# Attention with a second, transposed score product and sums of exponentials from a ones product

## What was changed

The exponential no longer comes from the first scores. After the first score product, VectorE still takes the maxima and ScalarE or VectorE the any-flags; per chunk, these become two rows (high and low part of half the negated maximum, with a large negative number where the row is void), are transposed on TensorE ("M"), and are copied by DMA under the 96 rows of parts. A second score product with keys on the partitions takes 98 rows and subtracts the maximum in the product. ScalarE takes its exponential from PSUM straight into the transposed buffer, GpSimd multiplies it by the exponential of the bias ("SC"), and a product with ones makes the sums beside the output ("O"). Division now follows the product with v. The product with ones replaces the row sums, and the transposes of probabilities go. At the start, the broadcast of three vectors by TensorE ("B") becomes a DMA, and TensorE runs 16 and 5 spare bf16 products before its first steps. All the step lists are rearranged.

```diff
-                elif kind == "EX":
-                    k = step[1]
...
-                        ins = act.activation(heads[g].prob[:, k % PROB_BUFS, i, :], heads[g].neg_t[:, k % 2, i, :], ACT.Exp,
-                                             bias=heads[g].neg_max[:, col:col + 1], scale=-1.0,
-                                             accum_out=heads[g].row_sum[:, col:col + 1])
...
 (ScalarE, P)
-                    act.activation(heads[g].prob_t[:, chunk_place(g, c), :, 2 * pr:2 * pr + 2, qb * P:(qb + 1) * P],
-                                   banks[BANK[g, *step]][:, :].rearrange("p (a b m) -> p a b m", a=NB, b=2), ACT.Copy)\
+                    act.activation(heads[g].prob_t[:, chunk_place(g, c), b, 2 * pr:2 * pr + 2, :],
+                                   banks[BANK[g, *step]][:, :].rearrange("p (a m) -> p a m", a=2), ACT.Exp, scale=2.0)\
                         .then_inc(pT_free.sem(g), 1)
 (TensorE)
+            def keep_busy(tile, times):
+                for _ in range(times):
+                    pe.matmul(tile[:, 0:NODES], ones[:, 0:P], ones[:, :], start=True, stop=True)
-                if kind == "B":
-                    i = step[1]
-                    pe.wait_ge(row_loaded, 16)
-                    pe.matmul(tile[:, 0:H], ones[0:1, :], vecs[0:1, i, :], start=True, stop=True).then_inc(row_full, 1)
+                    if step == ("T", 0, 0) and g == 0:
+                        keep_busy(tile, BUSY["T"])
+                        pe.wait_ge(consts, 7)
...
+                elif kind == "M":
+                    c = step[1]
+                    pe.wait_ge(max_chain.sem(g), max_chain.at(g, MAX_STEPS * c + 4))
+                    for b in range(NB):
+                        parts = heads[g].max_parts[:, b, :, :].rearrange("p a h -> p (a h)").bitcast(F32)
+                        ins = pe.transpose(tile[0:EXTRA_ROWS * HPC, b * P:(b + 1) * P], parts, ident[:, :])
+                    ins.then_inc(max_chain.sem(g), 1)
                 elif kind == "P":
...
+                    if k % PPC == 0:
+                        pe.wait_ge(spread[c % 2].sem(g), rows_spread(g, c))
+                    stack = heads[g].qk_stack[0:SPREAD_ROWS + EXTRA_ROWS]
+                    for i in range(2):
+                        head = 2 * pr + i
+                        ins = pe.matmul(tile[:, i * NODES:(i + 1) * NODES], stack[:, c % 2, head, 1, b * P:(b + 1) * P],
+                                        stack[:, c % 2, head, 0, :], start=True, stop=True)
+                    ins.then_inc(pT_full.sem(g), 1)
+                elif kind == "O":
...
+                    pe.wait_ge(prob_ready.sem(g), prob_ready.at(g, PPC * (c + 1)))
+                    sum_cols = slice(NODES + cols.start, NODES + cols.stop)
                     for b in range(NB):
-                        for i in range(2):
-                            col = (2 * b + i) * P
-                            ins = pe.transpose(tile[:, col:col + P], heads[g].prob[:, k % PROB_BUFS, i, b * P:(b + 1) * P],
-                                               ident[:, :])
-                    ins.then_inc(pT_full.sem(g), 1)
+                        for i in range(HPC):
+                            pe.matmul(tile[i * D:(i + 1) * D, sum_cols], one_rows[:, 0:D],
+                                      heads[g].prob_t[:, chunk_place(g, c), b, i, cols], start=b == 0, stop=b == NB - 1)
                     for b in range(NB):
                         for i in range(HPC):
                             head = HPC * c + i
                             ins = pe.matmul(tile[i * D:(i + 1) * D, cols], heads[g].v[:, b, head * D:(head + 1) * D],
                                             heads[g].prob_t[:, chunk_place(g, c), b, i, cols], start=b == 0, stop=b == NB - 1)
                     ins.then_inc(out_full.sem(g), 1)
 (VectorE: R and RS, the reciprocal and the any-flag of a pair, go; O)
+                    dve.tensor_scalar(sums, sums, TINY, None, ALU.max).then_inc(inv_ready.sem(g), 1)
...
+                    dve.reciprocal(sums, sums).then_inc(inv_ready.sem(g), 1)
...
+                    dve.tensor_tensor(heads[g].o_raw[:, c, cols], tile[:, cols], sums, ALU.mult)\
+                        .then_inc(out_free.sem(g), 1)
 (SyncE)
+            def spread_rows(g, c):
+                sp.wait_ge(max_chain.sem(g), max_chain.at(g, MAX_STEPS * (c + 1)))
+                sp.dma_start(heads[g].qk_stack[SPREAD_ROWS:SPREAD_ROWS + EXTRA_ROWS, c % 2, :, 0, :].bitcast(F32),
+                             heads[g].max_rows[0:EXTRA_ROWS * HPC, :].bitcast(F32)).then_inc(spread[c % 2].sem(g), 16)
```

More of the change, by code:

```diff
@@ L78 @@
 EARLY = 3
-WARM = 0
+BUSY = {"T": 16, "G": 5}
 SPREAD = ((0, 2), (1, 2), (0, 3))
-SPREAD_DMAS = len(SPREAD)
-SPREAD_ROWS = D * SPREAD_DMAS
+SPREAD_ROWS = D * len(SPREAD)
+EXTRA_ROWS = 2
+SPREAD_DMAS = len(SPREAD) + 1
+EDGE_DMAS = 4
+MAX_STEPS = 6
+NO_ROW = -30000.0
+TINY = 1e-30
 ALIGN = 32
@@ L345, in head_rooms @@
             b.prob_t = arena.cut("prob_t", CHUNK_BUFS, NB, HPC, NODES)
-            b.prob = arena.cut("prob", PROB_BUFS, 2, NODES)
             b.neg_t = arena.cut("neg_t", 2, 2, NODES)
+            plain = Arena(arena.name, arena.end)
+            b.sums, b.o_raw = (plain.cut(n, KC, NODES) for n in ("sums", "o_raw"))
             b.oT_hi, b.oT_lo = (arena.cut(n, KC, NODES, dt=F32R) for n in ("oT_hi", "oT_lo"))
@@ L357, in head_inputs @@
             b.v = arena.cut("v", NB, H)
+            b.edge = arena.cut("edge", NB, NODES)
+            b.max_parts = arena.cut("max_parts", NB, EXTRA_ROWS, HPC, dt=F32R)
+            b.max_rows = arena.cut("max_rows", NODES, dt=F32R)
             b.unused = arena.cut("unused", 2, NODES, dt=BF16)
-            b.neg_max, b.any_t, b.row_sum = (arena.cut(n, 2 * PAIRS) for n in ("neg_max", "any_t", "row_sum"))
-            b.inv_sum = b.row_scale = b.row_sum
+            b.neg_max, b.any_t = (arena.cut(n, 2 * PAIRS) for n in ("neg_max", "any_t"))
+            b.no_row, b.row_bias = (arena.cut(n, 2 * PPC) for n in ("no_row", "row_bias"))
             b.c_mv, b.c_var = arena.cut("c_mv", NB, 2), arena.cut("c_var", NB)
@@ L386, in build @@
         b_v, b_o = vecs[:, 6, :], vecs[:, 7, :]
-        ident, ones = always.cut("ident", P), always.cut("ones", P)
+        ident, ones = always.cut("ident", P), always.cut("ones", NODES, dt=BF16)
+        one_rows = always.cut("one_rows", NODES)
         power = always.cut("power", 2, NB)
@@ L396, in build @@
         head_a = head_rooms(rooms)
-        gnn_b = gnn_buffers(Arena("layers_b", always.end))
+        layers_b = Arena("layers_b", always.end)
+        gnn_b = gnn_buffers(layers_b)
+        rooms.end = max(rooms.end, layers_b.end)
         head_a = head_inputs(head_a, rooms, c_norm_a)
@@ L414, in build @@
         banks = [ctx.enter_context(nc.psum_tensor(f"ps_bank{i}", [P, 512], F32)) for i in range(8)]
-        row_loaded = ctx.enter_context(nc.semaphore("row_loaded"))
-        row_full = ctx.enter_context(nc.semaphore("row_full"))
-        row_ready = ctx.enter_context(nc.semaphore("row_ready"))
-        vec_loaded = ctx.enter_context(nc.semaphore("vec_loaded"))
+        vec_loaded = [ctx.enter_context(nc.semaphore(f"vec_loaded{i}")) for i in range(2)]
         weight_loaded = [ctx.enter_context(nc.semaphore(f"weight_loaded_{k}_{c}")) for k, c in PARTS]
@@ L472, in build, with parts_spread, rows_spread @@
         spread = [Count("spread0", 2 * SPREAD_DMAS, HEAD_LANES, 16), Count("spread1", SPREAD_DMAS, HEAD_LANES, 16)]
+        def parts_spread(g, c):
+            return spread[c % 2].at(g, SPREAD_DMAS * (c // 2) + len(SPREAD))
+        def rows_spread(g, c):
+            return spread[c % 2].at(g, SPREAD_DMAS * (c // 2 + 1))
         score_full = Count("score_full", PAIRS, HEAD_LANES)
@@ L475, in build @@
         any_ready = {engine: Count(f"any_ready_{engine}", PAIRS, HEAD_LANES) for engine in ("act", "dve")}
-        exp_ready = Count("exp_ready", PAIRS, HEAD_LANES)
-        inv_ready = Count("inv_ready", PAIRS, HEAD_LANES)
-        scale_ready = Count("scale_ready", PAIRS, HEAD_LANES)
-        prob_ready = {engine: Count(f"prob_ready_{engine}", PAIRS, HEAD_LANES) for engine in ("act", "pool")}
+        edge_loaded = Count("edge_loaded", EDGE_DMAS, HEAD_LANES, 16)
+        edge_ready = Count("edge_ready", 1, HEAD_LANES)
+        max_chain = Count("max_chain", MAX_STEPS * KC, HEAD_LANES)
+        prob_ready = Count("prob_ready", PAIRS, HEAD_LANES)
+        sum_ready = Count("sum_ready", KC, HEAD_LANES)
+        inv_ready = Count("inv_ready", 2 * KC, HEAD_LANES)
         pT_full = Count("pT_full", PAIRS, HEAD_LANES)
@@ L482, in build @@
         out_hi = Count("out_hi", KC, HEAD_LANES)
+        out_split = Count("out_split", KC, HEAD_LANES)
         def tile_index(kind, i):
@@ L558, in stack_parts, with load_edge @@
                 pairs = (0, 2 * PPC - PAIRS, PPC)[c]
-                if score_full.due(g, pairs):
-                    sp.wait_ge(score_full.sem(g), score_full.at(g, pairs))
```

(189 more changed lines are left out.)

78 lines of the change are left out of this document (23 added, 55 removed), and 261 rows, old and new, of tables (GPSIMD_ORDER, SCALAR_ORDER, TENSOR_ORDER, VECTOR_ORDER).

## What the kernel has to compute

```python
h = jnp.maximum(_layernorm(x, axis=-1), 0.0)
x = x + _L0_gnn_ref(h, adj, ...)     # 2 layers of masked bilinear attention, plus layer norm
h = jnp.maximum(_layernorm(x, axis=-1), 0.0)
x = x + _L1_gnn_ref(h, adj, adj, Wq, Wk, Wv, bv, Wo, bo)
...
# _L1_gnn_ref: 12 heads of 32, 256 nodes, hidden 384
q, k, v = (x @ Wq.T), (x @ Wk.T), (x @ Wv.T + bv)        # split into heads
bias = (spatial_encoding + edge_encoding)[:, None]       # here adj + adj
scores = jnp.einsum('bqhd,bkhd->bhqk', q, k) * scale + bias
row_nonzero = jnp.any(scores != 0, axis=-1, keepdims=True)
scores = jnp.where(row_nonzero, scores, -jnp.inf)
p = jnp.nan_to_num(jax.nn.softmax(scores, axis=-1))
out = jnp.einsum('bhqk,bkhd->bqhd', p, v).reshape(b, n, h)
return out @ Wo.T + bo
```

## Baseline

| what | value |
|---|---|
| time, median of 3 | 247.35 us (247.31 to 247.47) |
| profiled execution: its own time, span of the slowest core | 249.21 us, 247.3 us |
| spans of the 8 cores | 244.7 to 247.3 us |
| PE busy | 234.7 us, 95% |
| DVE busy | 201.7 us, 82% |
| ACT busy | 154.8 us, 63% |
| POOL busy | 128.4 us, 52% |
| granted TensorE clock, core 3 | 1.00 in every stretch |
| ACT, exponential of one head, 128x256 | 506 ns, and 195 ns to read the sum |
| ACT, copy of a transposed pair, 128x512 | 586 ns |
| ACT, absolute sum of one head, 128x256 | 408 ns, and 192 ns to read the sum |
| DVE, absolute maximum of a pair, 128x512 | 675 ns |
| DVE, reciprocal; multiplication by the any-flag, of a pair | 157 ns; 183 ns |
| POOL, scaling of a pair, 128x512 | 1040 ns |
| DMA, spread of query and key parts, from issue to landing | 4.1 us |

### Its profile

How to read it: one execution, slowest core, us unless ns; L and a number is a source line. 1 busy time by engine, 2 the same in 40 slices (tenths; PEclk the granted TensorE clock), 3 DMA queues, 4 the chain that set the end, 5 groups by cost and what they waited for, 6 DMA issues and landing times.

```text
span 247.3 us, 5299 instructions; the slowest of 8 cores (244.7 to 247.3 us)
## 1 busy us (share of the span) xinstructions
PE 234.7 (95%) x1750; PEld 219.0 (89%) x1750; DVE 201.7 (82%) x647; ACT 154.8 (63%) x461; POOL 128.4 (52%) x172
## 2 busy tenths in 40 slices
PE   2899998999999999999999999999999999799995
PEld 0399997999999999999999989898898888796783
DVE  3557489988997696898988988997988889889972
ACT  2354480653222614118676599987987999989980
POOL 2231893385226639217348373358548364857650
PEclk9999999999999999999999999999999999999999
DMA  6999910003800000032800506800516756407102
GB/s 162 279 315 319 287 62 1 3 1 92 213 6 3 0 1 3 0 92 70 201 0 4 127 4 152 195 18 0 127 36 138 174 123 135 129 1 194 64 26 104
DMA packets 15676, 23.86 MB, mean 97 GB/s; under 512 B 1185, under 2 KB 12449, under 8 KB 15650
## 3 DMA queue, kind: packets, MB, share of 16 engines
q1 hardware_dynamic: 15648, 23.53, 36.0%
q10 hardware_dynamic: 2, 0.00, 0.0%
HBM read 12.52 MB, written 1.57 MB: 57 GB/s over the span
## 4 chain that ended last, share of the span: by engine, by line
PE 76%; DMA 8%; DVE 8%; issue 3%; SPq 3%; ACT 1%; POOL 1%; DVEq 0%; ACTq 0%
PE ps_bank L1069 51%; PE ps_bank L1213 7%; PE ps_bank L1165 5%; PE ps_bank L1202 4%; PE ps_bank L1234 4%; DMA heads_a_qk_stack<-heads_a_qk_parts 3%; DMA always_residual<-in_x 3%; SPq L562 2%; PE ps_bank L1121 2%; DMA heads_b_qk_stack<-heads_b_qk_parts 2%; PE ps_bank L1243 1%; PE ps_bank L1172 1%; DVE always_pre_stats L852 1%; DVE heads_b_neg_t L1015 1%; DVE layers_a_g_lo L933 1%
## 5 line engine op out<-in xcount | busy, mean ns | idle before, releaser
L702 POOL TENSOR_TENSOR heads_a_prob<-heads_a_prob,heads_a_row_sum 128x512 f32<-128x512 f32 x31 | 32.2, 1040 | 31.8 <-DVE heads_a_row_sum L1037 31.6
L796 ACT ACTIVATE heads_a_prob<-heads_a_neg_t,heads_a_neg_max 128x256 f32<-128x256 f32 x72 | 36.0, 506 | 4.2 <-PE ps_bank L1213 3.4
L1015 DVE CUSTOM_DVE_ANT_0 heads_a_neg_t<-ps_bank,heads_a_adj_c 128x256 f32<-128x256 f32 x72 | 27.5, 417 | 3.4 <-PE ps_bank L1202 2.6
L754 ACT ACTIVATE layers_a_g_hi<-ps_bank 128x512 fp32r<-128x512 f32 x18 | 10.7, 597 | 18.3 <-PE ps_bank L1069 18.3
L1213 PE MATMUL ps_bank<-always_ident,heads_a_prob 128*128 128x128 f32 x144 | 21.5, 273 | 0.8 <-POOL heads_a_prob L702 0.8
L828 ACT ACTIVATE heads_a_prob_t<-ps_bank 128x512 f32<-128x512 f32 x36 | 20.0, 586 | 0.4 <-PE ps_bank L1213 0.2
L1213 PEld LDWEIGHTS ps_bank<-always_ident,heads_a_prob 128*128 128x128 f32 x144 | 16.7, 140 | 2.5 <-issue 2.2
L687 POOL TENSOR_TENSOR layers_a_h_lin_lo<-layers_a_z,layers_a_h_lin_hi 128x384 fp32r<-128x384 f32 x12 | 11.4, 954 | 13.8 <-ACT layers_a_h_lin_hi L768 13.8
L702 POOL TENSOR_TENSOR heads_b_prob<-heads_b_prob,heads_b_row_sum 128x512 f32<-128x512 f32 x12 | 12.5, 1040 | 7.5 <-DVE heads_b_row_sum L1037 7.5
L1069 PE MATMUL ps_bank<-layers_a_hT_hi,layers_a_hi_left 128*128 128x256 f32 x54 | 16.1, 299 | 0.0
L1202 PE MATMUL ps_bank<-heads_a_qk_stack 96*128 96x256 f32 x72 | 14.9, 304 | 1.1 <-DMA heads_a_qk_stack<-heads_a_qk_parts 0.7
(11 more groups left out here) (267 smaller groups left out, 908.1 us busy)
## 6 DMA issues: line engine op xcount, KB each, us to landing
heads_a_qk_stack<-heads_a_qk_parts SPq DMA_DIRECT2D x27, 256.0 KB, 4.1
heads_b_qk_stack<-heads_b_qk_parts SPq DMA_DIRECT2D x9, 256.0 KB, 4.1
layers_a_raw_lin<-in_w SPq DMA_DIRECT2D x2, 576.0 KB, 12.5
layers_a_mask<-in_adj_b SPq DMA_DIRECT2D x3, 384.0 KB, 7.2
out<-always_residual SPq DMA_DIRECT2D x3, 384.0 KB, 2.5
always_vecs<-in_vec SPq DMA_DIRECT2D x1, 960.0 KB, 16.0
always_residual<-in_x SPq DMA_DIRECT2D x2, 384.0 KB, 11.5
layers_a_adj_tr<-in_adj_t SPq DMA_DIRECT2D x3, 256.0 KB, 6.7
```

The costliest lines, as they stand in the source:

```text
L702: pool.tensor_tensor(pair, pair, scale, ALU.mult).then_inc(prob_ready["pool"].sem(g), 1)
L754: act.activation(gnn[g].g_hi[:, c, :], banks[BANK[g, *step]][:, :], ACT.Copy).then_inc(gnn_hi[l].sem(g), 1)
L796: ins = act.activation(heads[g].prob[:, k % PROB_BUFS, i, :], heads[g].neg_t[:, k % 2, i, :], ACT.Exp, bias=heads[g].neg_max[:, col:col + ...
L1015: ins = dve.tensor_tensor_reduce(heads[g].neg_t[:, k % 2, i, :], banks[BANK[g, *step]][:, i * NODES:(i + 1) * NODES], heads[g].adj_c[:, qb ...
```

## A guess before measuring

TensorE was taken to bound the kernel: 247.35 us, +1 net TensorE work, -4 start, +2 last chunk, -1 ScalarE relief, +1 waits on the maxima and their copy, about 246.3 us, range 241.5 to 251.5 us.

## Timing with the edit

The kernel now needs 10.9% more time.

The changed kernel takes 274.4 us where the kernel before takes 247.4 us: it is slower by a factor of 1.109 (95% interval 1.107 to 1.112), 27 us. I had forecast 246.3 us with a range to 251.5 us. Of its four executions two took 274.3 and 274.6 us; the comparison leaves out the other two, 278.8 and 280.7 us, in each of which core 4 ran 4 to 5 us longer than the next slowest core. The profile is of the 280.7 us execution.

A forecast was written before the change was run, and what follows sets the result against it.

The forecast's parts named there:

- The large relief of VectorE: Whole kernel: ScalarE and VectorE lose exponential accumulation and reciprocals; pays only near the end, where ScalarE is busy 14.89 of 15 us.
- TensorE bounds the kernel, so the sum is made on TensorE: Whole kernel: TensorE is busy 234.7 of 247.3 us, idling mostly at the two ends, so it decides the time.
- Durations on TensorE: Second score product 0.24 us a pair, ones product about 12 us, maxima transposes 3 us; net about 1 us more, up to 6.
- The start, 4 us: Kernel start, without vector broadcasts and with spare products: 2 to 3 us from earlier start, 1.5 us from full pace.
- The end, 2 us longer: Last chunk: GpSimd multiplication (1.04 us) and a division after the product lengthen its way by about 2 us.
- The strongest way to slower: Second product's pairs save only 9 us; each chunk's maxima round, some 4 us, unhidden in last two graphs; near 252 us.
- Range and chances: Whole kernel: 241.5 to 251.5 us; chances 0.55 faster by over 0.2%, 0.08 within it, 0.37 slower.

## Review

### Why the prediction was wrong

The main cause of the loss is the division of the softmax on VectorE, which moved from two columns of sums per pair to whole tiles behind the product with v. With the clamp (a maximum with a tiny constant) and the reciprocal of the sums taken out, the kernel took 263 to 264 us instead of 274.4 us: 11 of the 27 us. Most of it is the reciprocal: 1753 ns for 128x256, thirteen instructions (11 on a whole tile, 2 on half a one), some 21 us of VectorE, against 157 ns for the two columns of a pair before. With the reciprocal alone taken out the median core (the median of the eight cores' spans) fell by 8 to 10 us, with the clamp alone taken out by 3 us.

- **"The large relief of VectorE": wrong, the step that failed most.** The prediction counted the reciprocals that go and, of those that come, only one division at the very end. The others stood in the diff. On core 2 the reciprocals take 21.2 us, the clamps 8.4 us, the multiplications by the inverse 5.2 us and the small instructions for the maxima some 12 us: 47 us. The old division (48 times 157 + 183 ns, 16.3 us), the flags moved to ScalarE (28 times 675 ns, 18.9 us) and some smaller work go against that, and VectorE's busy time rose from 201.7 us to 215.1 us there, and to 223.0 us on core 4 (durations overlap a little, so these sums don't give the difference exactly). The Trainium skill, page "VectorE: DVE Perf Modes", section "First, the fixed hardware budget", says that a reciprocal is an iterated division with a repeat count of 8. By the 0.96 GHz of that page I estimate 8.3 ns an element; the trace has 6.3 ns ((1753 - 157) / 254), so the direction agrees, and where the two differ the measured number decides.
- **"TensorE bounds the kernel, so the sum is made on TensorE": right for the first 120 us, wrong after.** From 60 to 120 us TensorE is busy some 59.8 us in both kernels; from 120 to 220 us 97.8 us before (core 3) and 90.3 us after (core 2). Without the ones products, 12 us of TensorE's work, the changed kernel didn't get faster at all (277.6 us). In part that is the clock, which fell with the work: on cores with the same granted clock of 0.968 the spans were 2 to 4 us shorter. TensorE's share of the chain that ends last fell from 76% to 56%. With the division out and the multiplication by the bias narrowed to 32 columns it was 77% again, but leaving out the ones products there as well gave only some 3 us.
- **Durations on TensorE: mostly right.** Four pairs of the second score product (eight products) take 0.96 us in the chain and two pairs take 0.48 to 0.50 us, so 0.24 us a pair as forecast; a pair by itself took 0.43 us between 231 and 236 us of core 2, where the granted clock was 0.66. The product with v and the ones product take 0.86 and 1.00 us a chunk. The two transposes of a chunk's maxima take 0.38 to 0.59 us in the chain, not 0.26 us. What the forecast left out is that TensorE would wait for the maxima, 5.0 us on core 2. TensorE's own work did grow by little. It just didn't decide.
- **The start, 4 us: right in kind, its size too small.** First products at 8.9 instead of 13.4 us, at full pace from 10.1 instead of 16.9 us, after 5 products instead of 16: 4.5 us from the start, where 2 to 3 us were forecast, and about 1 us from the pace, where 1.5 us were.
- **The end, 2 us longer: wrong, the largest miss in place.** From the end of the first score products to the end of the kernel it takes 35.5 us (core 2) instead of 13.9 us. Counting one multiplication and one division for the last chunk missed that 13 second products and 6 chunks are left there, and that GpSimd (1.28 us a pair, not 1.04 us) and VectorE (1.32 + 1.76 + 0.43 = 3.5 us a chunk with a waiting clamp) take them one by one. Narrowing the multiplication to 32 columns gave 5 us alone, and 3 us with the division out.
- **The strongest way to slower** was told as second products that save only 9 us, and a round of maxima, transpose and DMA that isn't hidden. It wasn't the main one: the second products mostly took the forecast 0.24 us a pair, and with the rows of the maxima copied early the median core stayed at 270.5 to 271.2 us. Of the round, TensorE's waits for VectorE's part show, 3.6 to 5.5 us on each core; with the division taken out they were 0.3 to 2.1 us, so most of them belong to the division. Its price, 252 us, was far too small.
- **Range and chances.** I gave faster 55% and slower 37%; the range ended 23 us too low, because the sum held only 2 us for the work that VectorE and GpSimd gain, all of it for the last chunk.

With division, full multiplication and ones product all left out, 256.5 to 258.3 us remain in three of four executions, 9 to 11 us over the kernel before. That rest isn't settled, and what the rearranged lists of steps cost by themselves wasn't tested. Two things are seen in it and not proved. TensorE waits 6.2 us for the query and key parts by DMA on core 2 of the full changed kernel, and 8.7 us on the profiled core with all three left out (1.7 us before); without division and with the narrow multiplication, three of those waits follow in the chain directly on a second product, which now holds the half of the double buffer longer. The chain of that kernel runs through five such transfers on every core (23.3 us of transfer on core 4), that of the kernel before through two or three (12.2 us on core 3). A third buffer wasn't tried. And the granted clock is 0.96 to 0.99 where it was 0.998 to 1.000; it falls to the lower level, 1.2 GHz, behind TensorE's idle stretches. On core 2 of the full changed kernel the last products start after 4.1 us of idling, at first every 0.17 us, and from 262 to 265 us every 0.32 us, with a granted clock of 0.50 (PE, PEld, DVE, ACT, POOL busy; granted clock; DMA share, GB/s):

```profile
262.00:265.00 3.00, 3.00 (x11) 2.77 (x10) 1.93 (x4) 0.62 (x2) 1.47 (x3) 0.50 0.00 0
```

One core without the division had a clock of 1.000 and still took 257.4 us, so the clock isn't most of it.

### What to carry to other kernels

When a reduction moves to TensorE by a ones product, as here, its result is as wide as the output, and so is every operation that follows (6.3 ns an element for the reciprocal). Look in a trace for what a reciprocal takes per element before that, and divide where there are few columns. Whether another engine would do it better wasn't tried. A bound holds for the stage where it was read: when a change adds steps between engines behind the busiest one, add up each of those engines for the stretch after the last work that can hide them. And look for instructions of VectorE that will stand beside a row of GpSimd's on the same memory.

### What the hardware showed that I had not expected

- A clamp from SBUF to SBUF (128x256, 0.29 us alone) waits for GpSimd's multiplications. Elsewhere on these cores it took 0.29 to 1.4 us, at most about one multiplication, but 8.43 us on core 4, behind the rest of a row of eight. The Trainium skill, page "SBUF — State Buffer", section "Who interferes with whom", says that such an operation can take a pair of ports that VectorE and GpSimd share, and that whoever comes first holds it for a whole instruction. The waits near 1.3 us agree, and with the multiplications narrowed to 0.32 us no clamp took over 0.71 us. That one clamp waits through a row of instructions is what these traces add: on core 0 the same clamp, in the same row, took 0.87 us.
- The reciprocal on the same tile never waited: 1.74 to 1.75 us in every place, also without the clamp ahead of it.
- The wait can decide the metric. With the rows of the maxima copied early, one core of eight met it in the profiled execution: its span was 280.7 us, and the median core's 270.5 us.
- With less work on TensorE its granted clock was lower: 0.937 on core 0 without the ones products, 0.968 with them; on the median core about 0.95 and 0.98.
- At the start of the kernel before, products follow each other every 0.21 us with a granted clock of 1.00 in the trace (13 to 17 us), and every 0.12 us from 3.5 us after the first; with spare products ahead, the full pace is there 1.2 us after the first.
